# Cross-attention on 8 cores: the queries of two batches in plain float32, with all engines' orders rewritten

## The edit

For batches 0 and 1 the queries are made by plain float32 products of the loaded x^T and the loaded Wq, without the scale, which is applied where the product is read (`query_scale`). The first batch's product no longer waits for rounded or subtracted operands. Batches 2 and 3 stay split; batch 2's x^T is now split by GpSimd (as batch 1's was), and the splits of batch 0 (ScalarE, VectorE) and the old ones of batch 2 (ScalarE, VectorE) are gone. Wq is still rounded and subtracted, for batches 2 and 3. The second batch's product now stands ahead of the first transposes, and the keep-warm products are moved. The transfers are reordered: x^T of batches 1 and 2 ahead of the constants and the context rows of path B (`c_raw`), `wkca` behind `wv` and `wvca`, the second half of the context ahead of `wqT`, x behind `wout`. The calls on all engines are in another order.

```diff
-WARM_UP, WARM_COLS = 18, 256
-WARM_BEFORE_CHUNK, WARM_BEFORE_TRANSPOSES = (3, 4), 10
+WARM_UP, WARM_COLS = 17, 256
+WARM_BEFORE_CHUNK, WARM_BEFORE_QUERIES = (10, 0), 6
+DIRECT = (0, 1)
...
+        def query_scale(b):
+            return SCALE if b in DIRECT else 1.0
...
+            sp.dma_start(m.xT[:, 1, :, :], xT[1]).then_inc(s.xT_loaded[1], 16)
+            sp.dma_start(m.xT[:, 2, :, :], xT[2]).then_inc(s.xT_loaded[2], 16)
             sp.dma_start(m.const[:, :], const).then_inc(s.const_loaded, 16)
             sp.wait_ge(s.c_zeroed, 1)
             for slot in range(2):
                 at = SLOT * slot + D
                 sp.dma_start(m.c_raw[at:at + NM * T, :, :], c_rows).then_inc(s.c_loaded, 16)
-            sp.dma_start(m.xT[:, 1, :, :], xT[1]).then_inc(s.xT_loaded[1], 16)
-            sp.dma_start(m.xT[:, 2, :, :], xT[2]).then_inc(s.xT_loaded[2], 16)
...
-            def project_first_queries():
...
+            def project_queries_whole(b, chunks):
+                pe.wait_ge(s.xT_loaded[b], 16)
+                for k in chunks:
+                    if b == 0:
+                        if k > 0:
+                            keep_warm(WARM_BEFORE_CHUNK[k - 1])
+                        pe.wait_ge(s.wq_loaded[k], 16)
+                    rows = slice(0, 128 if k < NX - 1 else SLOT)
+                    last = mm(q_bank[b][:, 0:H + HT], m.xT[rows, b, k, :], m.wq[rows, k, :],
+                              start=(k == 0), stop=(k == NX - 1))
+                if NX - 1 in chunks:
+                    last.then_inc(s.qm_made, 1)
...
             pe.wait_ge(s.warm_zeroed, 1)
             keep_warm(WARM_UP)
-            project_first_queries()
-            keep_warm(WARM_BEFORE_TRANSPOSES)
-            pe.wait_ge(s.ident_made, 1)
+            project_queries_whole(0, range(NX))
+            project_queries_whole(1, range(NX - 1))
+            project_queries_whole(1, range(NX - 1, NX))
             transpose_queries(0)
-            project_queries(1, range(NX))
+            keep_warm(WARM_BEFORE_QUERIES)
+            project_queries(2, range(NX))
             scores_B(0)
-            project_queries(2, range(NX))
             project_keys(0, 0, m.t_bank[0])
             project_keys(0, 1, m.t_bank[1])
             last_rows()
+            project_values(0)
             transpose_maxima(0)
-            project_values(0)
...
-            split_x(0, 1)
...
+                v.scalar_tensor_tensor(by_head(m.m_res[:, :]), by_head(q_bank[b][:, H:H + HT]), query_scale(b),
+                                       m.m_parts[:, :, 0, :], ALU.mult, ALU.subtract).then_inc(s.m_res_made, 1)
```

More of the change, by code:

```diff
@@ L221, in semaphores @@
     s.x_rounded = sem("x_rounded")
-    s.x_low = sem("x_low")
-    s.x_split = sem("x_split")
     s.last_x_low = sem("last_x_low")
     s.last_x_split = sem("last_x_split")
-    s.second_x_rounded = sem("second_x_rounded")
-    s.second_x_split = sem("second_x_split")
+    s.third_x_rounded = sem("third_x_rounded")
+    s.third_x_split = sem("third_x_split")
     s.c_rounded = sem("c_rounded")
@@ L373, in _ @@
             sp.dma_start(m.caT[:, :, 0:BT], caT).then_inc(s.ca_loaded, 16)
-            sp.dma_start(m.wkca[:], wkca).then_inc(s.ca_loaded, 16)
             sp.dma_start(m.wv[:, :, :], wv).then_inc(s.wv_loaded, 16)
             sp.dma_start(m.wvca[:], wvca).then_inc(s.wvca_loaded, 16)
-            at = HEAD_MASK + (NX - 1) * HEADS
-            sp.dma_start(m.last_mask[SLOT:128, :], const[0:SLOT, at:at + HEADS]).then_inc(s.last_mask_loaded, 16)
-            sp.dma_start(m.x[:, 0, :, :], x[0]).then_inc(s.x_loaded[0], 16)
+            sp.dma_start(m.wkca[:], wkca).then_inc(s.ca_loaded, 16)
+            sp.dma_start(m.cT[:, 1, :, :], cT[1]).then_inc(s.cT_loaded[1], 16)
             sp.dma_start(m.wqT[:, 0:NX - 1, :], wqT[:, 0:NX - 1, :]).then_inc(s.wqT_loaded, 16)
+            sp.dma_start(m.last_mask[SLOT:128, :], const[0:SLOT, HEAD_MASK + (NX - 1) * HEADS:HEAD_MASK + NX * HEADS]
+                         ).then_inc(s.last_mask_loaded, 16)
             sp.dma_start(m.wqT[SLOT:128, NX - 1, :], wqT[0:SLOT, NX - 1, :]).then_inc(s.wqT_loaded, 16)
             sp.dma_start(m.wout[:, :, :], wout).then_inc(s.wout_loaded, 16)
-            sp.dma_start(m.cT[:, 1, :, :], cT[1]).then_inc(s.cT_loaded[1], 16)
-            sp.dma_start(m.bias[:, :], bias).then_inc(s.bias_loaded, 16)
+            sp.dma_start(m.x[:, 3, :, :], x[3]).then_inc(s.x_loaded[3], 16)
+            sp.dma_start(m.x[:, 0, :, :], x[0]).then_inc(s.x_loaded[0], 16)
             sp.dma_start(m.x[:, 1, :, :], x[1]).then_inc(s.x_loaded[1], 16)
             sp.dma_start(m.x[:, 2, :, :], x[2]).then_inc(s.x_loaded[2], 16)
+            sp.dma_start(m.bias[:, :], bias).then_inc(s.bias_loaded, 16)
             sp.dma_start(m.xT[:, 3, :, :], xT[3]).then_inc(s.xT_loaded[3], 16)
-            sp.dma_start(m.x[:, 3, :, :], x[3]).then_inc(s.x_loaded[3], 16)
             sp.wait_ge(s.vw_rounded, 1)
@@ L443, in split_last_x @@
                 b = B - 1
-                pool.wait_ge(s.x_rounded, 3)
+                pool.wait_ge(s.x_rounded, 1)
                 g.tensor_tensor(m.x_l[:, b, :, :], m.xT[:, b, 0:NX - 1, :], m.x_h[:, b, 0:NX - 1, :], ALU.subtract
@@ L458, in place_sums, with split_third_x @@
                 pool.wait_ge(s.g_sums_placed, 1)
[L460 to L469, removed]
+            def split_third_x():
+                pool.wait_ge(s.xT_loaded[2], 16)
+                g.tensor_copy(m.x_h[:, 2, :, :], m.xT[:, 2, :, :]).then_inc(s.third_x_rounded, 1)
+                pool.wait_ge(s.third_x_rounded, 1)
+                g.tensor_tensor(m.x_l[:, 2, :, :], m.xT[:, 2, 0:NX - 1, :], m.x_h[:, 2, 0:NX - 1, :], ALU.subtract
+                                ).then_inc(s.third_x_split, 1)
+                pool.wait_ge(s.third_x_split, 1)
+                upper = m.x_h[SLOT:128, 2, NX - 1, :]
+                g.tensor_tensor(upper, m.xT[SLOT:128, 2, NX - 1, :], upper, ALU.subtract).then_inc(s.third_x_split, 1)
+                pool.wait_ge(s.third_x_split, 2)
             def value_residue(b):
@@ L495, in split_probs_A, with zero_g, zero_low_wout @@
                 pool.wait_ge(s.p_split, 2 * b + u + 1)
[L497 to L501, removed]
+            def zero_g():
+                g.memset(m.g[:, :, :, :, :], 0.0).then_inc(s.g_zeroed, 1)
+                pool.wait_ge(s.g_zeroed, 1)
+            def zero_low_wout():
+                g.memset(m.wout_l[0:SLOT, NX - 1, :].bitcast(f32), 0.0).then_inc(s.wout_zeroed, 1)
+                pool.wait_ge(s.wout_zeroed, 1)
+            zero_g()
+            split_third_x()
+            place_sums()
             split_context(0)
-            place_sums()
             value_residue(0)
             split_context(1)
+            zero_low_wout()
             low_values(0)
+            add_bias(0)
+            value_residue(1)
             split_probs_A(0, 0)
             split_probs_A(0, 1)
-            value_residue(1)
+            add_bias(1)
             low_values(1)
-            add_bias(0)
+            split_last_x()
             split_probs_A(1, 0)
+            add_bias(2)
+            value_residue(2)
             split_probs_A(1, 1)
-            split_last_x()
-            value_residue(2)
             low_values(2)
-            add_bias(1)
             split_probs_A(2, 0)
-            split_probs_A(2, 1)
             value_residue(3)
             low_values(3)
-            add_bias(2)
-            add_bias(3)
+            split_probs_A(2, 1)
             split_probs_A(3, 0)
             split_probs_A(3, 1)
+            add_bias(3)
         @block.tensor
@@ L547, in project_queries @@
                 if 0 in chunks:
[L548 to L552, removed]
+                    if b == 2:
+                        pe.wait_ge(s.third_x_split, 2)
+                        pe.wait_ge(s.wq_zeroed, 1)
+                        pe.wait_ge(s.wq_repeated, 1)
+                        pe.wait_ge(s.wq_split, NX)
                     else:
@@ L614, in transpose_queries @@
             def transpose_queries(b):
+                if b == 0:
+                    pe.wait_ge(s.ident_made, 1)
                 pe.wait_ge(s.q_copied, b + 1)
@@ L816, in _ @@
             last_rows()
+            project_values(0)
             transpose_maxima(0)
-            project_values(0)
             turn_last_rows()
+            scores_A(0)
+            transpose_queries(1)
             shifted_scores_B(0)
-            scores_A(0)
             keys_behind_wq()
+            project_values(1)
             transpose_scores_A(0, 0)
-            transpose_queries(1)
             transpose_scores_A(0, 1)
@@ L828, in _ @@
             values_through_wout()
-            project_values(1)
             scores_C(0)
@@ L832, in _ @@
             transpose_maxima(1)
+            transpose_queries(2)
             apply_probs_A(0, 0)
+            shifted_scores_B(1)
             apply_probs_A(0, 1)
-            shifted_scores_B(1)
             scores_A(1)
```

(195 more changed lines are left out.)

## The computation

```python
enc, ca = ctx[:, :-4, :], ctx[:, -4:, :]
query = x @ Wq
hs = mha(query, enc @ Wk, enc @ Wv)                       # path A
ca_q1 = einsum('btc,th->bch', ca, Wq_ca)[:, indices, :]
ca_hs1 = mha(ca_q1, x, x)                                 # path B
ca_hs2 = mha(ca_hs1 @ Wq, ca @ Wk_ca, ca @ Wv_ca)         # path C
out = (hs + ca_hs2) @ Wout + b_out + x
```

## Baseline

| what | value |
|---|---|
| time, median of 3 runs | 70.69 us (70.67 to 70.78) |
| profiled execution, slowest core (core 2), first to last instruction | 69.3 us |
| spans of the 8 cores in it | 67.5 to 69.3 us |
| PE busy | 61.6 us (89%) |
| DVE busy | 53.0 us (76%) |
| ACT busy | 41.4 us (60%) |
| POOL busy | 30.4 us (44%) |
| chain that ended last | PE 61%, DVE 17%, issue 8%, DMA 8% |

### One profiled run, no edit

One profiled execution on the slowest core, in us unless ns is written; L12 is line 12 of the kernel. 1 busy time (PEld: TensorE's weight loads), 2 busy tenths in 40 slices (PEclk: granted clock), 3 DMA queues, 4 the chain that ended last, 5 costly groups with the idle time before them and its releaser, 6 DMA issues.

```text
span 69.3 us, 1773 instructions; the slowest of 8 cores (67.5 to 69.3 us)
## 1 busy us (share of the span) xinstructions
PE 61.6 (89%) x634; PEld 51.3 (74%) x634; DVE 53.0 (76%) x141; ACT 41.4 (60%) x97; POOL 30.4 (44%) x51
## 2 busy tenths in 40 slices
PE   4996699969999997599999999999899999899740
PEld 3752468769769995499989899997788788697520
DVE  3051686899769999756799967977979999999850
ACT  5250518394969959884765870757989189541400
POOL 5996081630001380687710079524563749940000
PEclk9999857999999999999999999999999999999999
DMA  0888988999999200002236002000000000030013
GB/s 0 238 101 210 196 278 244 228 269 309 288 343 324 102 0 0 0 9 95 95 93 185 10 0 98 3 3 0 5 0 9 0 0 0 0 104 0 0 70 119
DMA packets 4640, 6.98 MB, mean 101 GB/s; under 512 B 936, under 2 KB 3048, under 8 KB 4632
## 3 DMA queue, kind: packets, MB, share of 16 engines
q1 hardware_dynamic: 4632, 6.87, 34.8%
HBM read 5.89 MB, written 0.98 MB: 99 GB/s over the span
## 4 chain that ended last, share of the span: by engine, by line
PE 61%; DVE 17%; issue 8%; DMA 8%; SPq 1%; ACT 1%
DMA wq<-in_wq 8%; PE b_bank L701 5%; PE s_bank L731 4%; PE b_bank L649 4%; PE s_bank L533 4%; PE b_bank L709 4%; PE t_bank L740 4%; PE a_bank L757 3%; PE r L619 3%; PE r L539 2%; PE r L540 2%; PE a_bank L630 2%; DVE s L1258 2%; PE s_bank L665 2%; DVE y L1295 1%
## 5 line engine op out<-in xcount | busy, mean ns | idle before, releaser
L493 POOL TENSOR_TENSOR p_lo<-pA,p_hi 124x512 f16<-124x512 f32 x8 | 9.3, 1161 | 8.4 <-ACT p_hi L958 6.7
L533 PE MATMUL s_bank<-warm 128*128 128x256 bf16 x35 | 7.4, 389 | 1.0 <-DVE warm L1106 1.0
L473 POOL TENSOR_TENSOR v_res<-v_nat,v_hi 124x320 f32<-124x320 f32 x4 | 3.1, 769 | 8.7 <-ACT v_nat L894 8.5
L533 PEld LDWEIGHTS s_bank<-warm 128*128 128x128 bf16 x35 | 4.5, 141 | 3.0 <-DVE warm L1106 1.0
L950 ACT ACTIVATE pB<-t_bank 128x512 f32<-128x512 f32 x8 | 4.5, 589 | 2.7 <-PE t_bank L687 2.7
L479 POOL TENSOR_TENSOR v_lo<-v_res,v_mid 124x320 bf16<-124x320 f32 x4 | 3.1, 770 | 6.4 <-ACT v_mid L894 6.4
L1187 DVE TENSOR_REDUCE maxB<-s_bank 128x4 f32<-128x512 f32 x8 | 5.3, 684 | 0.7 <-PE s_bank L665 0.5
L1187 DVE TENSOR_REDUCE maxA<-s_bank 128x4 f32<-128x496 f32 x8 | 5.2, 667 | 0.3 <-PE s_bank L731 0.3
L1220 DVE TENSOR_TENSOR shift<-s_bank,maxA 128x496 f32<-128x496 f32 x8 | 5.2, 669 | 0.1
L955 ACT ACTIVATE pA<-t_bank 124x512 f32<-124x512 f32 x8 | 4.8, 598 | 0.4 <-PE t_bank L740 0.3
L740 PE MATMUL t_bank<-ident,shift 128*124 128x128 f32 x32 | 5.0, 279 | 0.0
(11 more groups left out here) (206 smaller groups left out, 207.0 us busy)
## 6 DMA issues: line engine op xcount, KB each, us to landing
x<-in_x SPq DMA_DIRECT2D x4, 256.0 KB, 8.6
xT<-in_xT SPq DMA_DIRECT2D x4, 192.0 KB, 4.6
out<-y SPq DMA_DIRECT2D x4, 160.0 KB, 1.8
cT<-in_cT SPq DMA_DIRECT2D x2, 256.0 KB, 7.1
wqT<-in_wqT SPq DMA_DIRECT2D x1, 512.0 KB, 7.1
wout<-in_wout SPq DMA_DIRECT2D x1, 480.0 KB, 9.0
vw<-vw_parts SPq DMA_DIRECT2D x3, 160.0 KB, 3.0
wq<-in_wq SPq DMA_DIRECT2D x2, 176.0 KB, 4.2
```

The source lines that it names most:

```text
L473: g.tensor_tensor(by_head(m.v_res[0:SE, :]), by_head(m.v_nat[0:SE, :]), m.v_hi[0:SE, b % 2, :, 0:D], ALU.subtract).then_inc(s.v_res_made, 1)
L493: g.tensor_tensor(m.p_lo[0:SE, u, :, :], m.pA[0:SE, u, :, :], m.p_hi[0:SE, u, :, :], ALU.subtract).then_inc(s.p_split, 1)
L533: mm(m.s_bank[0][:, 0:WARM_COLS], m.warm[:, :], m.warm[:, 0:1].to_broadcast([128, WARM_COLS]), start=True, stop=True)
```

## Forecast, written ahead of the run

The start was taken to bound the gain: Wq's landing, rounding and first query product, then keys at most about 1.7 us earlier, limited by the context's split. About 1.5 us reaches the end: 70.69 - 1.5 = 69.2 us, range 68.2 to 70.6.

## On the chip

Run time went down by 4.2%.

The changed kernel took 67.33 us (67.08 to 67.71, 4 runs) against 70.68 us before, 3.35 us less by the medians. The ratio of the two is put at 0.9577, with a 95% interval of 0.9532 to 0.9621, which is 2.99 us (2.68 to 3.31). About 1.5 us was forecast, and the measured time is outside the range.

A forecast was written before the change was run, and what follows sets the result against it.

The forecast's parts named there:

- The forecast of 1.5 us: Whole kernel: about 1.5 us of the keys' 1.7 us reach the end, 70.69 - 1.5 = 69.2 us.
- The same work follows: Behind the start of the keys: TensorE nearly gapless with the same work, so about 1.5 of 1.7 us reach the end.
- The first batch's queries 1.8 us earlier: Start: plain products run as Wq lands, so batch 0's queries are ready at about 8.3 us instead of 10.14.
- The price of a product: Start: a plain float32 product of 352 columns takes about 0.66 us, three chunks 2.0 us.
- The feared half clock: Start: with 0.68 granted before, half clock would double the last two chunks' time and shrink the gain to about 0.5 us.
- The keys at most 1.7 us earlier, set by the split of the context: First key product: the context's split stays near 14.2 us, so keys move from 15.91 by at most about 1.7 us.
- VectorE "has 1.2 us less to do": Late part, VectorE busy 13.07 of 14.00 us: it starts earlier and has 1.2 us less to do.
- The slower rival: Path B's context rows land 1.6 us later, products at half clock, new orders open gaps: about 71.3 us; slower 0.16.

## Afterwards

### Why the prediction was wrong

The main cause of the gain is the new order of calls behind the start, not the float32 queries: with that order alone, and the queries left in split precision, the kernel took 68.66 us, 1.85 us (1.53 to 2.18) less than the one before. The new start alone gave 1.17 us (0.73 to 1.62), and the two ratios multiply to the measured one. The forecast of 1.5 us was for the start; the larger part was not in it.

- **"The same work follows", so about 1.5 us of the 1.7 reach the end: this is the step that failed.** It priced the rewritten orders at nothing, and named them only as a risk. With the new start and the old order behind it, the later stretches are as long as before (25.48 and 25.32 us against 25.49 and 25.31), and 1.17 us reach the end. The new orders shortened the stretch from first to last finished batch from 25.31 to 24.14 us, with or without the new start, and the one ahead of it from 25.49 to 25.05, or to 24.52 together with the new start. With the late third of the order alone, and the two calls that feed it, the kernel took 69.38 us against 70.69.
- **The first batch's queries 1.8 us earlier: not so.** The forecast was that float32 products can run as Wq lands, with no rounding or subtraction in between. They do so on core 2: from the start of the rounding of Wq's last chunk to the first reader of the queries it took 2.56 us before (7.62 to 10.18) and 0.92 after (8.42 to 9.34). But that rounding itself began 0.8 us later there, so the reader came only 0.84 us earlier. Over the eight cores the median of the first reader did not fall at all: 8.39 us before, 8.66 after. On core 4, for one, Wq's last chunk was being rounded from 6.19 us on, and TensorE was still at the ten products on zeros ahead of the second chunk, which began at 7.01.
- **The price of a product: nearly right.** Estimated at 0.66 us; four took 3.02 us, 0.76 each. The feared half clock didn't come: 1.00 was granted between 7 and 12.4 us on every core. Before, core 2 alone had 0.68 there, and the other seven 1.00, so that fear was read from an exception.
- **The keys at most 1.7 us earlier, set by the split of the context: right in its mechanism.** On core 2 they used to begin 1.66 us behind the end of that split (14.25 to 15.91), with the third batch's query product, which waited for VectorE, in between. Now that product begins at 12.47 instead of 14.54, and the keys follow the split after 0.29 us (14.03 to 14.32). On core 2 they moved by 1.59 us; but core 2 had the latest start of the eight cores before, and the medians moved from 14.82 to 13.65, by 1.17 us.
- **VectorE "has 1.2 us less to do": more than that, and worth nothing late.** The four splitting rows that it lost took 2.0 us before (0.7 for the first batch, 1.3 for the third), and all lay ahead of 14.5 us. In the stretch from first to last finished batch it was busy for 22.25 us with the new start and the old order, as before (22.20). Only the new order brought that to 20.9, and TensorE's idle time from 1.19 to 0.54. In the kernel before, VectorE was busy for 13.07 of the 14 us from 51 to 65, and the chain that ended last ran on it from 51.30 to 64.61: that was the place to look. The largest single difference in that stretch is one instruction of VectorE, the normalisation of the third batch's path C: 1.24 us in the old order, where it ran beside a subtraction on GpSimd, and 0.25 us in the new one. That this instruction made the gain fits the rows, but no run moved it alone.
- **The slower rival.** The context rows of path B were used later: their first use moved from 8.81 to 10.78 us. VectorE had other work right up to it both times, so a wait for their landing is not shown. The scores that need them moved by 0.35 us, from 13.59 to 13.94, and TensorE went on without a gap of note. The gaps that new orders can open are real, but showed only in mixtures: with the old late order on three engines and the new one on GpSimd the kernel took 76.28 us, with 4.7 us of TensorE's waits on GpSimd.

The float32 products put in place of the split ones, with nothing else moved, gave 0.48 us (0.25 to 0.71). The rest of the start's gain came with its order of calls and transfers and the third batch's split on GpSimd, which were not taken apart.

### What to carry to other kernels

When a diff also rewrites the order of calls, price the order as a term of its own: cut the old trace at marks that both kernels have, and ask of each stretch which engine ends last there, not only how early it can begin. Look there for an instruction that takes several times as long as its like (here 1.24 us against 0.26), and for what runs beside it. Read the marks and the granted clock on all cores, since the slowest core's start may be an outlier. To test an order in parts, look first at the waits where old and new order meet; a wait of 1.4 us there hid a gain of 1.3.

### What was not expected of the hardware

GpSimd can apparently hold up VectorE without any data between them. In the traces of eight kernels (the two compared here and six mixtures of their orders), on all eight cores of each, VectorE's normalisation of the third batch's path C ends 0.11 to 0.12 us behind the end of a subtraction on GpSimd. It took 1.23 to 1.25 us where the two began together, 0.79 to 0.81 where GpSimd was 0.48 us ahead, 0.35 to 0.36 where it was 0.92 us ahead, and about 0.25 where it was 1.02 us ahead. That the one waited for the other is read from these rows; no run took GpSimd's instruction away.

A short wait can cost more than itself, on some cores only. In the changed kernel with its last third in the old order on all engines, TensorE waited about 1.5 us for GpSimd on all eight cores. Core 1 kept a granted clock of 1.00 (2.4 GHz) in the 5 us from 42 to 47. Core 0 waited until 42.40 us, was busy, and fell to 0.50 (1.2 GHz) from 43.82 to 47.24; its stretch from first to last finished batch took 27.57 us, against 26.05 on core 1. In each of the eleven executions of that kernel one to five cores had a mean granted clock of 0.967 to 0.975 and ended at 67.7 to 69.6 us; the others had 0.992 or more and ended at 65.9 to 68.0. The Trainium skill, "TensorE: Matmul & The Clock Gate", section "What's actually happening", says that a gate passes half or all of the clock's pulses by how busy the engine has recently been. The trace agrees in direction on core 0; on core 1 the same wait had no such effect.
